# Unscaled queries and keys, their low parts straight from PSUM, keys first, and a different warm-up of TensorE

**Profiler page.** One profiled execution on the slowest core, in us unless ns is written; L12 is line 12 of the kernel. 1 busy time (PEld: TensorE's weight loads), 2 busy tenths in 40 slices (PEclk: granted clock), 3 DMA queues, 4 the chain that ended last, 5 costly groups with the idle time before them and its releaser, 6 DMA issues.

```text
span 223.1 us, 4447 instructions
## 1 busy us (share of the span) xinstructions
PE 196.6 (88%) x1274; PEld 159.0 (71%) x1274; DVE 127.1 (57%) x401; ACT 133.8 (60%) x363; POOL 86.2 (39%) x167
## 2 busy tenths in 40 slices
PE   3997998899999976799999799999999999999222
PEld 0375875555557856555479799999999999999111
DVE  0275895698659895777468774333333333664224
ACT  2367497875552748644645587666666667766322
POOL 8200000000000407774000477777777777554400
PEclk9999999999999997899999999999999999999855
DMA  4999996000000001111660011115433461111262
GB/s 134 280 191 145 285 359 241 3 0 0 0 3 0 0 1 45 53 47 47 133 142 1 26 50 59 51 47 133 115 103 107 120 207 58 37 67 54 84 188 94
DMA packets 24743, 20.69 MB, mean 93 GB/s; under 512 B 3888, under 2 KB 20528, under 8 KB 24720
## 3 DMA queue, kind: packets, MB, share of 16 engines
q1 hardware_dynamic: 21648, 15.21, 27.9%
q0 software_dynamic: 2496, 5.13, 7.2%
q10 hardware_dynamic: 576, 0.08, 0.3%
HBM read 11.19 MB, written 9.21 MB: 91 GB/s over the span
## 4 chain that ended last, share of the span: by engine, by line
PE 73%; DVE 9%; issue 6%; DMA 5%; ACT 4%; SPq 1%; POOL 0%; POOLq 0%; DVEq 0%; ACTq 0%
PE ps_s L631 19%; PE ps_s L640 18%; PE ps_o L504 11%; PE ps_s L462 5%; PE ps_s L486 5%; DMA conv_wt_sb<-conv_wt 2%; PE ps_o L549 2%; DVE s_rows L891 2%; PE ps_a L432 2%; DMA lse_bc<-ys_scratch 2%; PE ps_o L462 2%; PE ps_a L444 2%; PE ps_o L554 1%; ACT qk_hi L704 1%; ACT qk L708 1%
## 5 line engine op out<-in xcount | busy, mean ns | idle before, releaser
L807 ACT ACTIVATE plan<-ps_s,w_now 128x128 f32<-128x128 f32 x184 | 52.6, 369 | 30.9 <-PE ps_s L631 30.8
L408 POOL DMA_INDIRECT ys_scratch<-s_rows,qk_hi x46 | 44.9, 976 | 40.8 <-DVE s_rows L1131 33.1
L640 PE MATMUL ps_s<-w_sb,plan 128*128 x368 | 49.0, 276 | 1.4 <-ACT plan L807 1.4
L631 PE MATMUL ps_s<-xt_sb,w_now 128*128 128x128 f32 x368 | 49.3, 277 | 0.5 <-ACT xt_sb L800 0.5
L640 PEld LDWEIGHTS ps_s<-w_sb,plan 128*128 128x128 f32 x368 | 44.7, 192 | 1.9 <-issue 1.8
L631 PEld LDWEIGHTS ps_s<-xt_sb,w_now 128*128 128x128 f32 x368 | 44.7, 192 | 0.9 <-issue 0.7
L1131 DVE TENSOR_TENSOR s_rows<-ps_s,b_sb 128x128 f32<-128x128 f32 x46 | 13.4, 292 | 45.0 <-PE ps_s L640 43.3
L402 POOL DMA_INDIRECT xs_scratch<-seeds,slot_of x32 | 31.6, 986 | 17.0 <-issue 7.9
L504 PE MATMUL ps_o<-plan,vs_sb 128*128 128x512 f32 x64 | 30.6, 601 | 2.2 <-ACT plan L738 1.9
L715 ACT ACTIVATE plan<-s_rows,row_min 128x1024 f32<-128x1024 f32 x16 | 18.4, 1152 | 15.4 <-DVE s_rows L891 14.7
L738 ACT ACTIVATE plan<-negz,col_min 128x1024 f32<-128x1024 f32 x16 | 18.3, 1146 | 11.8 <-PE ps_o L504 8.3
(11 more groups left out here) (151 smaller groups left out, 243.1 us busy)
## 6 DMA issues: line engine op xcount, KB each, us to landing
w_sb<-w SPq DMA_DIRECT2D x2, 2048.0 KB, 16.8
qk_hi<-xs_scratch SPq DMA_DIRECT2D x46, 64.5 KB, 2.1
xs_scratch<-negz SPq DMA_DIRECT2D x2, 774.0 KB, 12.5
xs_scratch<-lse_bc SPq DMA_DIRECT2D x2, 709.5 KB, 14.2
x_sb<-x SPq DMA_DIRECT2D x4, 256.0 KB, 4.8
negz<-ys_scratch SPq DMA_DIRECT2D x4, 256.0 KB, 4.1
lse_bc<-ys_scratch SPq DMA_DIRECT2D x4, 256.0 KB, 4.0
ys_scratch<-s_rows,qk_hi POOLq DMA_INDIRECT x46, 2.3
```

The lines of the kernel that those rows point to most:

```text
L408: pool.indirect_dma_start((ys0_dram, ys1_dram)[g // TB], bass.IndirectOffsetOnAxis(xs_sb[:, g % ROWS, C:C + 1].bitcast(I32), 0), ys_sb[:, ...
L631: mm = pe.matmul(ps_h[:, g % 2, tile(k)], w1_now[:, g % RING, tile(k)], xt_sb[:, g % 2, :], start=True, stop=True)
L640: mm = pe.matmul(ps_y[:, g % 2, :], act_g[:, g % 4, tile(k)], w2_sb[:, bass.ds(expert[g], 1), k, :].rearrange("p o c -> p (o c)"), start=( ...
L807: ins = act.activation(act_g[:, g % 4, tile(k)], ps_h[:, g % 2, tile(k)], ACT.Gelu, bias=w1_now[:, g % RING, H + k:H + k + 1])
```

**Timings so far.**

| what | value |
|---|---|
| median time, 3 runs | 223.83 us |
| the profiled execution's own time | 224.94 us |
| its span in the profile | 223.1 us |
| mean granted clock of TensorE | 0.963 |
| busy: TensorE / VectorE / ScalarE | 196.6 / 127.1 / 133.8 us |
| first product on image data | 3.53 us |
| first product of a row tile | 21.93 us |
| granted clock in every stretch from 0 to 66 us | 1.00 |

**Task.**

```python
B, D, N = 2, 128, 1024            # x: (2, 128, 32, 32)
# layer 1, on xc = x normalised over its channels
qkv = einsum('bchw,oc->bohw', xc, W) + b
q, k, v = split(qkv)              # q and k each divided by D ** 0.25
negC = einsum('bnd,bmd->bnm', q, k)
u    = logm - logsumexp(negC, axis=-1)
vpot = logm - logsumexp(negC + u[..., None], axis=-2)
pi   = exp(negC + u[..., None] + vpot[:, None, :])
x    = x + einsum('bnm,bmd->bnd', pi, v)
# layer 2, on tokens t of x, normalised over channels
top_w, top_i = top_k(t @ Wg + bg, 2); top_w = softmax(top_w)
out = sum over the 2 experts e of top_w[e] * (gelu(t @ W1[e] + b1[e]) @ W2[e] + b2[e])
x   = x + out
```

**Change tried.** The scale of the logits (with its sign, since the kernel works with negated logits) moves from the queries and keys into the store of the row tile. ScalarE copies each half of queries and keys once (the high part) instead of twice; the low part is formed by VectorE from the PSUM bank itself, with the bias added in the same instruction. The buffer `qk`, the scaled bias and its two small instructions go. The order of the eight query and key products becomes `QK_ORDER`. The first row tile asks for the keys of both halves and only the first half of the queries; the value product of the second half is issued after row tile 0, and VectorE adds the value biases of image 0 after row tiles 0 and 1. Five throwaway products come before the first mean, and six instead of fourteen before the query and key products. For image 1, products, copies and low parts follow the new order inside the column tiles.

```diff
-    QK_SCALE = 1.0 / C ** 0.25
+    LOGIT_SCALE = -1.0 / C ** 0.5
...
+        QK_ORDER = [(0, 0), (0, 1), (1, 1), (1, 0), (2, 0), (2, 1), (3, 1), (3, 0)]
...
         def qk_bank(u, w):
-            return ps_s[:, u, w, :] if u < 2 else ps_a[:, (u + w) % 2, :]
+            if u < 2:
+                return ps_a[:, 0, :] if (u, w) == (1, 0) else ps_s[:, u, w, :]
+            return ps_a[:, 1 if (u, w) == (2, 1) else 0, :]
 
         def v_bank(u):
-            return ps_a[:, u % 2, :]
+            return ps_a[:, 0 if u == 1 else 1, :]
...
         def qk_low(engine, u, w):
-            engine.wait_ge(qk_hi_done, 2 * u + w + 1)
-            engine.wait_ge(qk_full, 2 * u + w + 1)
+            engine.wait_ge(qk_hi_done, QK_ORDER.index((u, w)) + 1)
             lo, hi = (a[:, u // 2, w, cols(u % 2)] for a in (qk_lo, qk_hi))
-            engine.tensor_tensor(lo, qk[:, w, :], hi.bitcast(F32), ALU.subtract).then_inc((q_split, k_split)[w], 1)
+            engine.scalar_tensor_tensor(lo, qk_bank(u, w), qk_bias[:, w:w + 1], hi.bitcast(F32), ALU.add, ALU.subtract)\
+                .then_inc((q_split, k_split)[w], 1)
...
     # TensorE
             def qk_product(u, w):
...
-                if (u, w) == (3, 0):
-                    pe.wait_ge(qk_full, 2 * u)
-                if (u, w) == (3, 1):
-                    pe.wait_ge(v_done, u)
+                if (u, w) == (3, 1):
+                    pe.wait_ge(q_split, 3)
+                if (u, w) == (3, 0):
+                    pe.wait_ge(k_split, 4)
...
             def v_product(u):
-                if u >= 2:
-                    pe.wait_ge(qk_full, 2 * u + 1)
+                if u == 1:
+                    pe.wait_ge(q_split, 2)
+                if u == 2:
+                    pe.wait_ge(k_split, 3)
+                if u == 3:
+                    pe.wait_ge(v_done, 3)
...
             def row_logits(b, i):
                 if i == 0:
+                    pe.wait_ge(q_split, 2 * b + 1)
+                    pe.wait_ge(k_split, 2 * (b + 1))
+                if i == NT // 2:
                     pe.wait_ge(q_split, 2 * (b + 1))
-                    pe.wait_ge(k_split, 2 * (b + 1))
...
             pe.wait_ge(norm_consts, 1)
+            keep_warm(5, ps_o[:, 1, 0:P])
             for piece in (norm_mean, norm_var):
...
             gate_mean()
-            keep_warm(14, ps_o[:, 1, 0:P])
-            for u in range(2):
-                for w in range(2):
-                    qk_product(u, w)
-            for u in range(2):
-                v_product(u)
+            keep_warm(6, ps_o[:, 1, 0:P])
+            for u, w in QK_ORDER[0:4]:
+                qk_product(u, w)
+            v_product(0)
             for b in range(B):
                 for i in range(NT):
...
                     row_logits(b, i)
+                    if b == 0 and i == 0:
+                        v_product(1)
...
-                        if i == 3:
-                            qk_product(u, 0)
-                        if i == 4:
-                            qk_product(u, 1)
+                        if i in (3, 4, 5):
+                            qk_product(*QK_ORDER[i + 1])
+                        if i == 6:
                             v_product(u)
-                        if i == 5:
                             qk_product(u + 1, 0)
-                        if i == 6:
-                            qk_product(u + 1, 1)
                             v_product(u + 1)
...
     # ScalarE
             def qk_copy(u, w):
-                bias_scale = dict(bias=qk_bias_s[:, w:w + 1], scale=QK_SCALE * (1 - 2 * w))
-                act.wait_ge(qk_mm, 2 * u + w + 1)
-                act.activation(qk_hi[:, u // 2, w, cols(u % 2)], qk_bank(u, w), ACT.Identity, **bias_scale)\
+                act.wait_ge(qk_mm, QK_ORDER.index((u, w)) + 1)
+                act.activation(qk_hi[:, u // 2, w, cols(u % 2)], qk_bank(u, w), ACT.Identity, bias=qk_bias[:, w:w + 1])\
                     .then_inc(qk_hi_done, 1)
-                if u >= 1:
-                    act.wait_ge((q_split, k_split)[w], u)
-                act.activation(qk[:, w, :], qk_bank(u, w), ACT.Identity, **bias_scale).then_inc(qk_full, 1)
...
     # VectorE
-            dve.wait_ge(conv_in, 16 * 3)
-            for w in range(2):
-                dve.tensor_scalar(qk_bias_s[:, w:w + 1], qk_bias[:, w:w + 1], QK_SCALE * (1 - 2 * w), None, ALU.mult)\
-                    .then_inc(bias_set, 1)
...
-            for u in range(2):
-                for w in range(2):
-                    qk_low(dve, u, w)
-            for u in range(2):
-                add_v_bias(u)
+            for u, w in QK_ORDER[0:4]:
+                qk_low(dve, u, w)
...
-                dve.tensor_scalar(s_rows[:, j % NT, :], row_buf(j % NT).rearrange("p h n -> p (h n)"), 0.0, BIG,
-                                  ALU.add, ALU.min, accum_out=row_min[:, j:j + 1]).then_inc(row_min_done, 1)
+                dve.tensor_scalar(s_rows[:, j % NT, :], row_buf(j % NT).rearrange("p h n -> p (h n)"), LOGIT_SCALE, BIG,
+                                  ALU.mult, ALU.min, accum_out=row_min[:, j:j + 1]).then_inc(row_min_done, 1)
...
                     row_guard(b * NT + i)
+                    if b == 0 and i < 2:
+                        add_v_bias(i)
...
-                        if i == 7:
-                            qk_low(dve, u + 1, 0)
+                        if i == 7:
+                            qk_low(dve, u + 1, 1)
+                            add_v_bias(u)
...
                 if b + 1 < B:
+                    qk_low(dve, 2 * b + 3, 0)
                     add_v_bias(2 * b + 3)
-                    qk_low(dve, 2 * b + 3, 1)
```

More of the change, by code:

```diff
@@ L69, in metaformer_block @@
         qk_bias = sb("qk_bias", [P, 2])
-        qk_bias_s = sb("qk_bias_s", [P, 2])
         v_bias = sb("v_bias", [P, C])
@@ L92, in metaformer_block @@
         xn = sb("xn", [P, 2, HALF])
-        qk = sb("qk", [P, 2, HALF])
         qk_hi = sb("qk_hi", [P, B, 2, N], F32R)
@@ L162, in metaformer_block @@
         norm_consts = sem("norm_consts")
-        zeroed, consts_set, bias_set = sem("zeroed"), sem("consts_set"), sem("bias_set")
+        zeroed, consts_set = sem("zeroed"), sem("consts_set")
         before_set = sem("before_set")
@@ L166, in metaformer_block @@
         seed_step, seed_done, newt_step, norm_done = sem("seed_step"), sem("seed_done"), sem("newt_step"), sem("norm_done")
-        qk_mm, v_mm, qk_full, qk_hi_done, q_split, k_split, v_done = (
-            sem("qk_mm"), sem("v_mm"), sem("qk_full"), sem("qk_hi_done"), sem("q_split"), sem("k_split"), sem("v_done"))
+        qk_mm, v_mm, qk_hi_done, q_split, k_split, v_done = (
+            sem("qk_mm"), sem("v_mm"), sem("qk_hi_done"), sem("q_split"), sem("k_split"), sem("v_done"))
         row_mm, row_min_done, row_exp, col_mm = sem("row_mm"), sem("row_min_done"), sem("row_exp"), sem("col_mm")
@@ L426, in norm_mean @@
                 if u >= 2:
-                    pe.wait_ge(v_done, u - 1)
+                    pe.wait_ge(v_done, 2)
                 pe.matmul(ps_a[:, h, :], mean_w[:, :], x_sb[:, u // 2, cols(h)], start=True, stop=True).then_inc(mean_mm, 1)
@@ L514, in route_tokens @@
                 if b == 0:
-                    pe.wait_ge(qk_full, 2 * N_X)
+                    pe.wait_ge(q_split, N_X)
                     pe.wait_ge(v_done, N_X)
@@ L759, in _ @@
             act.wait_ge(norm_consts, 2)
-            act.wait_ge(bias_set, 2)
             for piece in (norm_square, norm_seed):
@@ L763, in _ @@
                     piece(u)
-            for u in range(2):
-                for w in range(2):
-                    qk_copy(u, w)
+            for u, w in QK_ORDER[0:4]:
+                qk_copy(u, w)
             for b in range(B):
@@ L791, in _ @@
                         if i >= 4:
-                            qk_copy(u + (i - 4) // 2, i % 2)
+                            qk_copy(*QK_ORDER[i])
                     if b >= 1 and i == 4:
```

**Forecast.** Until the first row tile at 21.93 us one serial chain through all engines bounds the kernel, later TensorE in the expert stage. Sum: -2.6 + 1.3 - 1.5 = -2.8 us, giving 221.0 us, 80% range 219.6 to 222.9.

**Effect.** Run time went down by 1.1%.

| what | before | after |
|---|---|---|
| median time, 14 runs each | 223.94 us | 221.41 us (220.13 to 223.22) |
| ratio, with its 95% interval | | 0.9894 [0.9865, 0.9922] |
| the profiled execution's own time | 224.94 us | 223.22 us |
| its span | 223.1 us | 221.4 us |
| mean granted clock of TensorE | 0.963 | 0.951 |

What follows compares the result with a forecast made beforehand.

Steps and rivals of the forecast that it cites:

- From the normalised half to the first row tile: Serial chain ahead of image 0's row tiles: four ScalarE copies instead of eight, 4.85 us in place of 7.43, 2.6 less.
- The row tiles give back 1.3 us: Image 0's row tiles: value biases of 1.28 us now between them, VectorE as full as TensorE, so 1.3 us longer.
- Ahead of the normalised half 1.5 us: Start of kernel: no bias-load wait, 0.45 us; with full speed from five early products about 1.6 to 2.1; 1.5 taken.
- The fourteen throwaway products hold TensorE until 15.19 us: Before the query and key products: in the old kernel they hold TensorE past the first normalised half, ready at 14.50 us.
- The new waits in the column tiles hide: Column tiles: new waits should cost nothing, as TensorE is continuously busy there with the same work.
- The rest only shifts: Expert stage: bound by TensorE, it only shifts in time; no gain or loss of its own.
- Six in place of fourteen products let TensorE fall back to half speed: Before query and key products: TensorE idles about 2 us, those and first row tiles double, about 226 us; slower by over 1%: 0.07.

**Why the prediction was right in its sum, and where its steps missed.**

It forecast 221.0 us with a range of 219.6 to 222.9 and a likely gain; measured were 221.41 us and a ratio of 0.9894 [0.9865, 0.9922].

All of the gain arises up to the end of image 0's row tiles: there the profiled changed kernel was 3.66 us ahead, 2.03 us of it before the first normalised half (the first 512 positions of image 0 after the layer norm) and 1.63 us behind it. The main cause, the largest part that the runs isolate, is the dropped second ScalarE copy of each half of queries and keys, with the low part taken straight from PSUM. With only the second copy put back into the changed kernel the median rose by 1.34 us, from 221.41 to 222.75, where the whole change was worth 2.53 (ratio 0.9959 [0.9935, 0.9984] against 0.9894 [0.9865, 0.9922]). The time from the first normalised half to the last store of image 0's row tiles rose with it from 17.00 to 18.20 us. Two kernels with the same warm-up and the same order for image 0, one the kernel before with both copies and one the changed kernel with a single copy, took 18.09 and 16.95 us for it. So the copies are worth 1.1 to 1.2 us there. Another 0.56 us of the run with the second copy put back arose in the column tiles, up to the last product with image 0's plan, and is no gain of the change, as the kernel before, with all its copies, was only 0.08 us slower there than the changed one (31.37 against 31.29 us).

The rest of the gain lies ahead of the row tiles too. The first normalised half was ready 2.03 us earlier in the profiled execution, 1.0 us with the old warm-up, by the missing wait for the bias load and by where TensorE's speed rose; and the throwaway products no longer hold TensorE behind it (0.5 us). No run changed the bias wait alone, so its share of the median is not shown. With both the old order for image 0 and the old warm-up put back the changed kernel took 222.05 us against 223.86 for the kernel before.

Point by point ("lead" is how much earlier something starts in the changed kernel than in the one before):

- **From the normalised half to the first row tile, forecast 4.85 us in place of 7.43.** Right in its result: 4.89 us. The terms it names do not give 4.85 in any way that can be retraced (the second half 2.05 us behind, one product of 0.86, a copy of 0.7 and a low part of 0.7 make 4.31; three products of 0.86 behind the half make 4.63). What ended last was TensorE's own queue: the second half 2.07 us behind the first, then 1.13 + 0.86 + 0.89 us of key, query and value products. And of the 2.54 us won some 0.5 is not the copies' but the throwaway products'.
- **The row tiles give back 1.3 us, because two value biases of 1.28 us join a VectorE that is full.** Mis-sized, with the wrong cause: they gave back 0.91 us, which is the 0.89 us of the value product that now stands between TensorE's row tiles. VectorE was not full. A store recorded with 1.23 us and a read of 0.08 behind it can follow the one before at 1.14 us when its input is ready, and TensorE needs 1.36 us for a tile; the interval of 1.36 us between stores before was TensorE's. With both value products and biases back ahead of the row tiles the last store came 16.95 us after the normalised half, against 17.00: the new order is worth nothing by itself.
- **Ahead of the normalised half 1.5 us: 0.45 from the missing bias wait, up to 2.1 in all if early products bring full speed.** The profile after showed 2.03 us, but other executions with the same early products showed the half ready at 12.35, 12.39 and 13.68 us beside this one's 12.47, and kernels without them at 13.38 and 13.52 us (before: 14.50). So the missing bias wait and the moment at which full speed comes together give 1.0 us without early products (13.52 against 14.50), and the early products up to 1.1 us more, or nothing. In the median the warm-up is not resolved. Put back into the changed kernel it cost 0.56 us (221.97 against 221.41) by the medians and nothing by the ratios (0.9886 against 0.9894); between the two kernels with the old order it was 0.64 us (222.05 against 221.41), with intervals that overlap. Put alone into the kernel before, the new warm-up gave nothing: 223.97 against 223.99 us.
- **The fourteen throwaway products hold TensorE until 15.19 us.** So in the trace before, and it cost something: with six in their place and five early ones, and nothing else changed, the time from the normalised half to the last store fell from 18.63 to 18.09 us. With the fourteen put back into the changed kernel it was 17.03 us in place of 17.00, because there they end about when the first normalised half is ready.
- **The new waits in the column tiles hide.** Right: the changed kernel's lead over the one before was 3.66 us ahead of them and 3.74 us behind them. What was not forecast is that under the new order the four copies would no longer hide there: put back, they cost 0.56 us.
- **The rest only shifts (forecast for the expert stage; nothing was forecast for the way there).** In the profiled executions this failed, and it hid the errors in the terms: the lead was 3.66 us at the end of image 0's row tiles, not the 2.8 of the sum. Behind a wait of TensorE of 3.0 us at the end of image 1's row tiles the granted clock fell to 0.50 in both kernels, in the changed one ahead of the transposes and in the one before in the middle of them, and the lead shrank from 3.75 to 2.95 us. With that wait filled by products the clock stayed at 1.00, and the way from the last row tile's store to the first product with image 1's plan took 8.07 us; in the seven kernels with the wait empty it took 8.68 (the kernel before) to 9.48 us (the changed one). The median with the wait filled was 220.29 us; its interval overlaps the changed kernel's, so a gain in time is likely and not shown. That the changed kernel loses more there than the one before is not shown either.
- **Six in place of fourteen products let TensorE fall back to half speed (226 us).** It did not happen: TensorE waited 1.64 us behind the six, and the following products ran at full speed (0.86 us for a pair).

So the sum came out near the time partly by luck: 0.5 us more than forecast was won ahead of the normalised half, 0.4 us less was given back in the row tiles, and part of that surplus was lost again behind the wait of 3.0 us, which the forecast did not have.

The profiled execution lost another 1.2 us in the expert stage (lead 2.95 us at its first product, 1.7 in the span), with the clock at 0.50 from 126 to 128 us. As this execution took 223.22 us and the median is 221.41, that second dip is likely no part of the median; no run was made on it. The Trainium skill (TensorE: Matmul & The Clock Gate, Part 1) says that the clock gate's default state is the throttled one and activity releases it, and that the number of slow products varies between runs of one kernel. The traces fit both: without early products the four variance products took 3.78, 2.85 and 2.84 us, and in two kernels that are the same up to there, with early ones, 2.20 and 3.24 us.

**What to carry to other kernels.**

Where a stage is one serial chain, count the passes of the engine that stands in it: a pass that only makes a second form of what PSUM already holds is taken out by letting the next engine read PSUM, and that was worth 1.1 to 1.2 us here, where reordering the same work gave nothing. What a part is worth is best read from two kernels that differ in it alone: the kernel with both order and warm-up put back seemed to give the copies 1.67 us, as it also ended a hold of TensorE worth 0.5. Moving work from in front of a loop into it is free only for an engine with slack there; read slack from how closely its instructions follow when their input is ready, not from their recorded length. And look for waits of TensorE far behind the change: time can be lost to the clock there. Filling such a wait with products took 0.6 to 1.4 us out of that stage, and likely 1.1 us off the median.

**What the runs showed of the hardware.**

- In the kernel before the granted clock read 1.00 from the first microsecond on, while four variance products took 3.78 us and eight products of the same shape later 3.60. The Trainium skill (TensorE: Matmul & The Clock Gate, Seeing it yourself) warns that the clock gate's trace events have been observed to be unreliable on trn2; at the start this trace agrees. There durations tell the speed (an estimate from them: 3.60 / 8 = 0.45 us per fp32 instruction of 512 columns at the full level of 2.4 GHz, 3.78 / 4 = 0.95 at that of 1.2 GHz), the granted clock does not. Later the two agree: 16 transposes took 3.67 us where the granted clock was 0.50 and 1.91 us where it was 1.00.
- With the same five early products, the variance products ran at full speed throughout in three profiled executions (2.20 us for four, or 1.02 to 1.13 us for a pair) and only in part in two (2.97 and 3.24 us for four). Four of these five kernels, the one with 3.24 us among them, run the same instructions up to there: where the speed rises differs from one execution to the next.
- A wait of TensorE of 3.0 us was followed by a granted clock of 0.50 in all seven kernels that had it, and by none where it was filled; a wait of 1.2 us in the expert stage was followed by such a stretch in two of eight executions.
- VectorE's stores of 128x1024 from PSUM are recorded with 1.22 us and a read of 0.08 behind, and follow each other at 1.14 us where their input is ready (80.21 to 81.35 us): the records overlap. ScalarE's copies of 128x512 are recorded with 0.68 to 0.73 us and follow at 0.57.
